# An adaLN block on one core: second LayerNorm turned by DMA, gated residual moved to the first down pass, prologue reordered

**Profiler page.** One profiled execution on the slowest core, in us unless ns is written; L12 is line 12 of the kernel. 1 busy time (PEld: TensorE's weight loads), 2 busy tenths in 40 slices (PEclk: granted clock), 3 DMA queues, 4 the chain that ended last, 5 costly groups with the idle time before them and its releaser, 6 DMA issues.

```text
span 904.7 us, 12513 instructions
## 1 busy us (share of the span) xinstructions
PE 862.5 (95%) x4050; PEld 409.8 (45%) x4050; DVE 506.3 (56%) x535; ACT 456.0 (50%) x528; POOL 216.9 (24%) x166
## 2 busy tenths in 40 slices
PE   2959799999999999999999999999999999999998
PEld 2833354444444444444444444454444444444443
DVE  4877856798988822288888537883222122212112
ACT  8869877887888800058888312234312311321320
POOL 2322541222222200022222212224312311320330
PEclk9968899999999999999999999999999999999999
DMA  8960602105543070022220413222001001001001
GB/s 297 340 104 25 185 1 70 43 28 133 116 107 88 0 128 0 28 78 70 71 70 0 163 35 105 70 87 87 0 24 46 0 16 54 0 12 58 0 0 46
DMA packets 36508, 63.02 MB, mean 70 GB/s; under 512 B 20720, under 2 KB 22640, under 8 KB 34816
## 3 DMA queue, kind: packets, MB, share of 16 engines
q1 hardware_dynamic: 36480, 62.65, 23.7%
HBM read 53.52 MB, written 4.93 MB: 65 GB/s over the span
## 4 chain that ended last, share of the span: by engine, by line
PE 75%; issue 11%; ACT 4%; DVE 4%; DMA 3%; POOL 1%; SPq 1%; POOLq 0%; DVEq 0%; ACTq 0%
PE bank L1152 21%; PE bank L966 13%; PE bank L968 13%; PE bank L967 13%; PE lora_bank L1169 11%; ACT dequant_region L456 2%; DMA z_region<-in_codes_m 2%; DVE dequant_region L640 1%; PE lora_bank L982 1%; DMA x_region<-in_wmod 1%; PE bank L953 1%; DMA down_weights_region<-in_scales_o 1%; ACT scratch_region L485 1%; DVE x_region L640 1%; PE lora_bank L1013 1%
## 5 line engine op out<-in xcount | busy, mean ns | idle before, releaser
L400 POOL TENSOR_TENSOR hidden_region<-scratch_region,hidden_region 128x512 f32 x112 | 142.0, 1268 | 505.8 <-ACT hidden_region L502 505.8
L1152 PE MATMUL bank<-x_region,dequant_region 128*128 (+1 forms) x896 | 194.2, 379 | 0.6 <-DVE scratch_region L835 0.6
L835 DVE SCALAR_TENSOR_TENSOR scratch_region<-bank,scratch_region 128x512 f32<-128x512 f32 x112 | 77.4, 691 | 193.5 <-PE bank L1152 146.1
L966 PE MATMUL bank<-x_region,weights_region 128*128 128x512 f16 x448 | 169.8, 379 | 2.0 <-DVE weights_region L686 2.0
L967 PE MATMUL bank<-x_region,weights_region 128*128 128x512 f16 x448 | 169.8, 379 | 0.0
L968 PE MATMUL bank<-x_region,weights_region 128*128 128x512 f16 x448 | 169.8, 379 | 0.0
L640 DVE SCALAR_TENSOR_TENSOR dequant_region<-dequant_region 128x1536 f32<-128x1536 f32 x70 | 154.2, 2203 | 3.1 <-ACT dequant_region L456 0.7
L502 ACT ACTIVATE hidden_region<-scratch_region 128x512 f32 (+1 forms) x112 | 70.5, 629 | 165.6 <-DVE scratch_region L835 165.5
L1152 PEld LDWEIGHTS bank<-x_region,dequant_region 128*128 x896 | 87.6, 98 | 106.3 <-issue 1.0
L456 ACT ACTIVATE dequant_region<-dequant_region 128x1536 f32<-128x1536 f32 (+1 forms) x68 | 105.5, 1555 | 0.0
L456 ACT ACTIVATE dequant_region<-z_region 128x1536 f32<-128x1536 int32 (+1 forms) x61 | 96.4, 1589 | 8.4 <-DMA z_region<-in_codes_m 6.0
(11 more groups left out here) (113 smaller groups left out, 833.7 us busy)
## 6 DMA issues: line engine op xcount, KB each, us to landing
dequant_region<-in_scales_m SPq DMA_DIRECT2D x28, 384.0 KB, 5.3
z_region<-in_codes_m SPq DMA_DIRECT2D x9, 768.0 KB, 6.8
z_region<-in_codes_a SPq DMA_DIRECT2D x4, 1024.0 KB, 7.8
z_region<-in_x SPq DMA_DIRECT2D x8, 512.0 KB, 6.7
weights_region<-in_x SPq DMA_DIRECT2D x8, 512.0 KB, 3.3
weights_region<-gates SPq DMA_DIRECT2D x16, 256.0 KB, 3.5
out<-weights_region SPq DMA_DIRECT2D x16, 256.0 KB, 2.0
down_weights_region<-in_codes_m SPq DMA_DIRECT2D x5, 768.0 KB, 6.5
```

The lines of the kernel that those rows point to most:

```text
L400: pool.tensor_tensor(dst[:, 1], hidden_row[:, s], dst[:, 0], ALU.subtract).then_inc(hid_lo, 1)
L835: dve.scalar_tensor_tensor(hidden_row[:, s], up_bank[s], scale, hidden_row[:, s], ALU.mult, ALU.mult)\
L966: pe.matmul(dst, lhs[0], rhs[0], start=first, stop=False)
L1152: last = pe.matmul(bk.rearrange("p (t n) -> p t n", t=4), F_gu[:, 2 * i + s, g, k * P:(k + 1) * P], h2T[:, bass.ds(4 * tg, 4), a, k], star ...
```

**Starting point.**

| what | value |
|---|---|
| median of 3 runs | 905.99 us (905.7 to 906.26) |
| profiled execution, its own time | 906.55 us |
| its span in the profile | 904.7 us |
| TensorE matmul (PE) busy | 862.5 us, 95% |
| VectorE (DVE) busy | 506.3 us, 56% |
| ScalarE (ACT) busy | 456.0 us, 50% |
| GpSimd (POOL) busy | 216.9 us, 24% |
| granted TensorE clock, mean | 0.981 |

**Task.**

```python
def _L0_attn_ref(x, ...):                    # weights: NF4[codes] * scales, plus lora
    q = _lin_lora(x, dequant(codes_attn[0]), ...)   # k, v alike
    attn = (q + k + v) / 3.0
    x1 = x + _lin_lora(attn, dequant(codes_attn[3]), ...)
    g, u = _lin_lora(x1, dequant(codes_gu[0]), ...), _lin_lora(x1, dequant(codes_gu[1]), ...)
    return x1 + _lin_lora(silu(g) * u, dequant(codes_down), ...)
def _L0_ffn_ref(x, W_gate, W_up, W_down):
    return (silu(x @ W_gate.T) * (x @ W_up.T)) @ W_down.T
mod = (silu(L0_c) @ L0_wmod).reshape(8, 6, 1, 512)
sa, ca, ga, sb, cb, gb = (mod[:, i] for i in range(6))
ga = (2 * (ga >= 0) - 1) * maximum(abs(ga), 0.25)   # gb alike
h = _layernorm(x) * (1 + ca) + sa
x = x + ga * _L0_attn_ref(h, ...)
h = _layernorm(x) * (1 + cb) + sb
x = x + gb * _L0_ffn_ref(h, ...)
```

**Change tried.**

- The second LayerNorm no longer uses TensorE or the modulation columns. VectorE subtracts the mean and multiplies by the modulation's scale row, multiplies by the deviation's inverse and adds its shift row, on token rows; ScalarE and GpSimd make the float16 halves, and a transposing DMA turns them.
- The modulation of the second LayerNorm and the two gates are made as rows in pairs (`mod_wide`), go through DRAM and come back broadcast to all partitions.
- The multiplication by the gate and the addition of the input rows are done on the first down pass's result; the second pass multiplies its own product by the gate and adds it. The input rows and gate rows of the first pass are loaded there, between the turned x1 tiles.
- In the prologue the order of loads, of LayerNorm pieces and of squares differs; `hmod1` has two buffers; VectorE modulates samples 5 and 7; the sum of unit 3 is split in three.

```diff
@@ -135,14 +138,20 @@
         qkvS = view(HID, 49152, f16, 2 * 2 * H).rearrange("p (s a n) -> p s a n", s=2, a=2)
         A_at = view(WTR, 0, f16, 4 * H)
         B_at = view(WTR, 4096, f16, 4 * H)
-        hmod1 = view(SR, 0, f32, 2 * H).rearrange("p (k n) -> p k n", k=KT)
-        rows = view(SR, 4096, f32, 2 * H).rearrange("p (j n) -> p j n", j=2)
+        hmod1 = [view(SR, 4096 * i, f32, 2 * H).rearrange("p (k n) -> p k n", k=KT) for i in range(2)]
 
 
         xr = view(WTR, 0, f32, 2 * H).rearrange("p (j n) -> p j n", j=2)
-        gateA = view(WTR, 4096, f32, H)
-        xn2 = view(SR, 0, f32, 2 * H).rearrange("p (j n) -> p j n", j=2)
-        hmod2 = view(SR, 4096, f32, 2 * H).rearrange("p (k n) -> p k n", k=KT)
+        gate0 = view(SR, 4096, f32, 2 * H).rearrange("p (s n) -> p s n", s=2)
+        gated = view(WTR, 0, f32, H)
+        gateA = view(WTR, 2048, f32, 2 * H).rearrange("p (s n) -> p s n", s=2)
+
+        hmod2 = view(SR, 0, f32, 2 * H).rearrange("p (j n) -> p j n", j=2)
+        halves = [[view(WTR, 6144, f16, 2 * H), view(LSH, 0, f16, 2 * H)],
+                  [view(SR, 4096, f16, 2 * H), view(SR, 6144, f16, 2 * H)]]
+        modB = view(DQ, MT * 2 * H * 2, f32, 2 * 2 * H).rearrange("p (s c n) -> p s c n", s=2, c=2)
+        mod_rows2 = view(HID, 53248, f32, H)
+        gate_rows = view(HID, 55296, f32, H)
         F_gu = view(DQ, 0, f16, MT * 2 * H).rearrange("p (m g n) -> p m g n", m=MT, g=2)
         F_d = view(WD, 0, f16, MT * H).rearrange("p (m n) -> p m n", m=MT)
         orow = view(WTR, 0, f32, 2 * H).rearrange("p (s n) -> p s n", s=2)
...
@@ -256,10 +273,11 @@
             sp.dma_start(csT.rearrange("p k b -> p (k b)"), cond).then_inc(cond_in, 16)
             load_codes_a(0)
             sp.dma_start(sc_q.rearrange("p t s -> p (t s)"), scales_qkv).then_inc(scq_in, 16)
+            sp.dma_start(lora_raw, lora).then_inc(lora_in, 16)
             load_scales_o(0, 1)
-            sp.dma_start(lora_raw, lora).then_inc(lora_in, 16)
+            load_wmod(0)
+            load_wmod(1)
             load_codes_a(1)
-            load_wmod(0)
             load_scales_o(1, 4)
...
             sp.wait_ge(lora_split, 2)
...
-            load_wmod(1)
...
@@ -291,19 +308,22 @@
             load_codes_a(3)
             load_x(4)
             load_x(5)
+            load_codes(0)
             sp.wait_ge(mod_done, 6)
             load_scales(0)
             load_scales(1)
-            load_codes(0)
             load_x(6)
...
+            def load_gate_row(dst, signal, c, b):
+                sp.dma_start(dst, gates_dram[c, b:b + 1].partition_broadcast(P).rearrange("p a n -> p (a n)"))\
+                    .then_inc(signal, 16)
+
+            def load_residual(i):
+
+                tt = (i + TT // 2) % TT
+                if i >= 2:
+                    sp.wait_ge(z_ready, i - 1)
+                sp.dma_start(xr[:, i % 2], x_rows[tt * P:(tt + 1) * P]).then_inc(xr_in[i % 2], 16)
+
+            for m in range(4, 8):
                 load_scales(m)
                 load_codes(m)
-                if m < 8:
-                    turn_x1(2 * m)
-                    turn_x1(2 * m + 1)
-                if m == 8:
-                    sp.wait_ge(lin_done, 4 + 9)
-                    sp.wait_ge(sq_ready, NS * 13)
-                    for tt in range(TT // 2):
-                        turn_x1(tt)
+                turn_x1(2 * m)
+                turn_x1(2 * m + 1)
+            load_scales(8)
+            load_codes(8)
+            load_scales(9)
+            sp.wait_ge(gates_out, 32)
+            load_gate_row(gate0[:, 0], gate0_in[0], 0, NB // 2)
+            load_gate_row(gate0[:, 1], gate0_in[1], 0, NB // 2 + 1)
+            sp.wait_ge(u_done, 4 * HALF)
+            load_residual(0)
+            load_residual(1)
+            sp.wait_ge(lin_done, 4 + 9)
+            sp.wait_ge(sq_ready, NS * 13)
+            for tt in range(TT // 2):
+                turn_x1(tt)
+            for i in range(2, TT):
+                if i >= 4 and i % 2 == 0:
+                    sp.wait_ge(z_gated, i - 2)
+                    load_gate_row(gate0[:, i // 2 % 2], gate0_in[i // 2 % 2], 0, (i // 2 + NB // 2) % NB)
+                load_residual(i)
+            load_codes(9)
+            for m in range(10, MT):
+                load_scales(m)
...
-            def load_residual(b):
-                wait(sp, x2_done, 2 * b)
-                sp.dma_start(xr[:, :, :], x_rows[bass.ds(b * SEQ, SEQ)].rearrange("(j p) n -> p j n", p=P))\
-                    .then_inc(xg_in, 16)
-                sp.dma_start(gateA[:, :], gates_dram[0, bass.ds(b, 1)].partition_broadcast(P)
-                             .rearrange("p a n -> p (a n)")).then_inc(xg_in, 16)
+            def load_mod(b):
+                if b >= 2:
+                    sp.wait_ge(shifted, 2 * (b - 1))
+                for c in range(2):
+                    sp.dma_start(modB[:, b % 2, c], gates_dram[2 + c, b:b + 1].partition_broadcast(P)
+                                 .rearrange("p a n -> p (a n)")).then_inc(modb_in[b % 2], 16)
+
+            def turn_h2(b):
+                for j in range(2):
+                    sp.wait_ge(h2_lo, 2 * b + j + 1)
+                    sp.dma_start(h2T[:, 2 * b + j].rearrange("p a k n -> p (a k) n"), halves[b % 2][j],
+                                 transpose=True).then_inc(turned[b % 2], 16)
 
             sp.wait_ge(gates_out, 32)
+            sp.wait_ge(rows2_out, 32)
+            load_mod(0)
+            load_mod(1)
             sp.wait_ge(u_done, 4 * MT)
-            load_residual(0)
-            with sp.Fori(1, NB) as b:
-                load_residual(b)
+            load_gate_row(gateA[:, 0], gateA_in[0], 0, 0)
...
             load_gate(0)
             with sp.Fori(0, 3) as tg:
                 store(tg)
@@ -368,6 +431,7 @@
...
-            def ln_normalise(c):
+            def ln_normalise(c, j):
 
...
-            def ln_first(c):
+            for c in range(2):
                 ln_power(c, 4)
-                ln_normalise(c)
-
-            ln_first(0)
-            ln_first(1)
...
-                ln_low(b, b, hT, hmod1)
+                ln_normalise(c, 0)
+                ln_normalise(c, 1)
+            for b in range(3):
+                ln_low(b, b, hT)
+            ln_power(2, 4)
+            ln_low(3, 3, hT)
+            ln_normalise(2, 0)
+            ln_normalise(2, 1)
+            ln_power(3, 4)
+            ln_low(4, 4, hT)
+            ln_normalise(3, 0)
+            ln_low(5, 5, hT)
+            ln_normalise(3, 1)
+            for b in range(6, NB):
+                ln_low(b, b, hT)
             with pool.Fori(0, HALF) as m:
                 mlp_tile(m, m)
             with pool.Fori(HALF, MT) as m:
                 mlp_tile(m, m - HALF)
 
-            ln_power(4, 2)
-            with pool.Fori(1, NB) as b:
+            def second_low(b):
+                rows2 = xr if b == NB - 1 else hmod2
+                for j in range(2):
+                    pool.wait_ge(h2_hi, 2 * b + j + 1)
+                    half = halves[b % 2][j]
+                    pool.tensor_tensor(half[:, H:2 * H], rows2[:, j], half[:, 0:H], ALU.subtract).then_inc(h2_lo, 1)
+
+            for b in range(NB - 1):
                 ln_power(4 + b, 2)
-                ln_low(NB + b - 1, b - 1, h2T, hmod2)
+                second_low(b)
...
-            def ln_modulate(L, b, kind, dst, hmod):
+            def ln_modulate(L, b):
                 act.wait_ge(ln_T, L + 1)
-                wait(act, ln_lo, L)
+                wait(act, ln_lo, L - 1)
                 for k in range(KT):
-                    last = act.activation(hmod[:, k], ln_bank(L)[k // 2][:, (k % 2) * SEQ:(k % 2 + 1) * SEQ],
-                                          ACT.Identity,
-                                          scale=modT[:, bass.ds(b, 1), kind + 4 + k],
-                                          bias=modT[:, bass.ds(b, 1), kind + k])
+                    last = act.activation(hmod1[L % 2][:, k], ln_bank(L)[k // 2][:, (k % 2) * SEQ:(k % 2 + 1) * SEQ],
+                                          ACT.Identity, scale=modT[:, b:b + 1, 4 + k], bias=modT[:, b:b + 1, k])
                 last.then_inc(ln_mod, 1)
+                ln_high(L, b)
+
+            def ln_high(L, b):
                 act.wait_ge(ln_mod, L + 1)
-                view4 = dst[:, bass.ds(2 * b, 2)].rearrange("p j a k n -> p a k j n")
-                act.activation(view4[:, 0], hmod.rearrange("p k (j n) -> p k j n", j=2), ACT.Copy).then_inc(ln_hi, 1)
+                view4 = hT[:, 2 * b:2 * b + 2].rearrange("p j a k n -> p a k j n")
+                act.activation(view4[:, 0], hmod1[L % 2].rearrange("p k (j n) -> p k j n", j=2), ACT.Copy)\
+                    .then_inc(ln_hi, 1)
 
...
+                    if i == 2 and u == 3:
+                        ln_modulate(1, 1)
+            for i in range(2):
                 square_m(0, 0, i, codesZ)
             attn_high(3)
-            for i in range(3, 5):
```

(204 more changed lines are left out.)

134 lines of the change are left out of this document (76 added, 58 removed).

**Estimate beforehand.** The prediction took TensorE to bound the kernel nearly everywhere after the prologue. It summed 8.5 us from the prologue and 3.5 us from tail and middle to 12 us, so 906 minus 12 gives 894 us, range 885 to 902.

**Effect.** Run time went down by 1.5%.

The changed kernel took 892.95 us (median of 4 runs, 890.1 to 893.45) against 905.85 us (905.16 to 906.26) for the kernel before in the same comparison: 12.9 us less, a ratio of 0.9852 with a 95% interval of 0.983 to 0.9874. The profiled execution has a span of 891.5 us, 13.2 us shorter than the 904.7 us of before.

The account below looks back on a forecast made before the run.

Parts of the forecast that it names:

- 8.5 us for the prologue: Prologue: 5 us from earlier modulation weights plus 4 us from the MLP's first codes, less 0.5 us for work moved behind.
- 3.5 us for the rest: Tail and middle: 7 us of transposes gone, less charges of 1.5 us, 1 us and 1 us; 3.5 us gained.
- 5 us from earlier modulation weights: Prologue: both modulation weights are asked for early, so the first attention unit was expected 5 us sooner.
- The codes' load, 4 us: Prologue: MLP's first codes load ahead of the gate rows, with one modulation less on ScalarE before the fold; 4 us gained.
- Transposes off TensorE, 7 us: Second LayerNorm: eight transposes for each of eight samples leave TensorE, 0.88 us a sample, 7 us gained.
- The first down pass, 1 us: First down pass: its input rows are queued behind eight turned tiles, 1 us lost.
- The strongest way to a slower kernel: First down pass starves at 16 tiles awaiting input rows: 1.5 us each, 24 us, time 918 us; slower given 0.07.
- After the last down product, 1.5 us: After the last down product: VectorE does two sums with rows instead of one normalisation, 1.5 us charged.
- Gate rows ahead of the first outputs, 1 us: Ahead of the first outputs: the last sample's turning and the gate rows come in series, 1 us lost.

**Why the prediction was right.**

The forecast of 894 us met 892.95 us, and its two sums, 8.5 us for the prologue and 3.5 us for the rest, met 9.35 us and 3.95 us in the profiles. Not every step holds, and that both sums came out so close is partly luck: in the prologue one term of 5 us had the wrong cause, and in the rest a loss of 4.7 us where 1 us was charged was made up by 2.3 us that were not forecast and by 1.5 us that were charged and not lost.

**The main cause.** The time fell by 12.9 us mainly because the attention units' sums reach the fold earlier; the second part is TensorE work that left the second down pass. The fold is the set of matmuls that multiplies one attention unit after the other into one matrix. Its last unit started at 94.78 us instead of 106.53 us, and 9.35 us of that lasted to the first MLP tile. TensorE's timeline, before and after:

```profile
106.53 0.23 PE L992 MATMUL bank<-constants_region 128*128 128x128 f16 x1 [0.58 <-DVE hidden_region L695]
```

```profile
94.78 0.23 PE L1121 MATMUL bank<-constants_region 128*128 128x128 f16 x1 [2.86 <-DVE hidden_region L791]
```

TensorE worked through its instructions in program order: before, its first fold stood until 53.4 us behind VectorE's small copy of modulation columns, which VectorE did behind the first product of unit 2, and ScalarE then stood 8.0 us for unit 1's sums behind that fold. With that one copy moved ahead and nothing else changed, the kernel before took 900.26 us instead of 905.37 us; in the changed kernel, with VectorE's step on the second LayerNorm's modulation rows put back behind the first product of unit 2, the time was 897.73 us instead of 892.95 us. With the statistics of samples 4 and 5 and the modulation of sample 2 put back ahead of the fold, it took 897.01 us. With the MLP's first codes loaded late again, 895.5 us. The three losses, 4.8, 4.1 and 2.6 us, add up to more than the 9.35 us, so they probably cover one another in part; no run undid two of them together. No run undid the second buffer of `hmod1`, VectorE's modulation of samples 5 and 7, or the split sum of unit 3 either.

Part of what this place of the step costs is TensorE's clock. The windows views of the first fold (12 matmuls; x14 counts two neighbours), before and after, show it at the lower of the clock's two levels (1.2 GHz, granted clock 0.50) and at the higher one (2.4 GHz, 1.00):

```profile
53.36:58.45 5.09, 5.09 (x12) 1.74 (x13) 5.02 (x11) 1.06 (x1) 2.02 (x1) 0.50 0.72 258
```

```profile
45.84:48.43 2.59, 2.59 (x14) 1.17 (x13) 2.59 (x3) 1.75 (x2) 0.00 (x0) 1.00 1.24 208
```

Before, TensorE had stood 4.8 us ahead of this fold; after, it went into it from other matmuls without a stop. With the step put back in the changed kernel TensorE stood 6.7 us and the fold took 4.98 us, again at the lower level. With the copy moved ahead in the kernel before it did not stand, yet its first nine matmuls of the fold still ran at the lower level, and the fold took 4.3 us, so the stop is not all that sets the clock there. The first fold ended 10.0 us earlier in the changed kernel (48.43 instead of 58.45 us), 2.5 us of it by the clock.

**The step that failed: 5 us from earlier modulation weights.** The prediction took TensorE's 17.1 us wait for its first weights and the second weights' landing at 24.1 us as time on the path. The first unit's sums came only 1.8 us earlier (35.77 instead of 37.59 us), since they then waited 2.9 us for the low-rank rows, and with the old order of the first loads the changed kernel took 891.29 us, no more than with the new. In place of these 5 us there was the copy, worth 5.1 us in the kernel before and 4.8 us in the changed one, which the prediction's own list of waits named (4.8 us behind VectorE's modulation columns) and which its sum left out. The total was right for a reason that was not given.

**The codes' load, 4 us: right in kind, its size not settled.** Put back late, it made ScalarE wait 5.7 us in the profiled execution, and the copy of unit 3's sums was 4.3 us late; by the medians it was worth 2.6 us, in an interval that touches that of the changed kernel. The prediction also named one LayerNorm modulation of ScalarE moved behind the fold; put back together with VectorE's statistics, which it did not name, it cost 4.1 us, and the trace puts that on VectorE.

**Transposes off TensorE, 7 us: right.** The second down pass went from 78.63 to 72.52 us, 6.1 us for seven samples, and the eighth sample's 0.88 us left the first group. The transposing DMAs hid behind 9.1 us of down product a sample.

**The first down pass, 1 us: mis-sized, it cost 4.7 us.** The prediction saw that input rows would stand behind eight turned x1 tiles (transposing DMAs). The sum needed their issue time: 1.33 us each on the SyncE queue, 10.9 us in one piece. VectorE stood 8.1 us for the third tile's rows, TensorE 2.8 us for its bank, and its granted clock then fell to the lower of its two levels (1.2 GHz, a mean of 0.71 over 322 to 326 us), which cost most of the other 1.9 us. With the turned tiles issued two at a time between the input rows, the pass took 72.6 us and the kernel 888.46 us. The strongest way to a slower kernel, a stall at each of the 16 tiles, did not come: past the piece, VectorE's work and the loads fitted inside the 4.53 us of each tile.

**After the last down product, 1.5 us: it cost nothing.** VectorE's two more row sums hid behind TensorE's first two tiles of the second MLP, and the 0.6 us wait of before went away. **Gate rows ahead of the first outputs, 1 us: right,** 1.2 us.

**Not forecast: 2.3 us in MLP tiles 0 to 6.** Before, TensorE waited 2.0 us for the weights of tile 3. SyncE's queue held the codes of tile 4 behind its stores of the gates, which waited for a second clamp at the end of tile 1. The queue's timeline of before (start, us, what):

```profile
207.65 0.36 SPq L305 DMA_DIRECT2D gates<-scratch_region  x1
...
210.11 0.38 SPq L234 DMA_DIRECT2D z_region<-in_codes_m  x1
```

and of the kernel after:

```profile
176.14 0.72 SPq L323 DMA_DIRECT2D gates<-hidden_region  x2
...
189.85 0.53 SPq L251 DMA_DIRECT2D z_region<-in_codes_m  x1
```

With both gates in one tile, one clamp serves both, the stores are issued 31 us earlier (22 us, counted from the first MLP tile), and the wait is gone. That the queue's wait is the cause is read from the traces; no run undid this alone.

**What to carry to other kernels.**

The longest wait on an engine's list need not be the one that costs: ask which later engine stood because of it, and try the cheapest single reordering in the old kernel. A small copy in the row of a busy engine can hold a whole stage when the consumer takes its work in program order, so put it right behind its producer. In a queue that issues DMAs one after the other, count the issue time of what stands ahead of an urgent load (here eight issues of 1.33 us), and interleave them.

**What was not expected of the hardware.**

- A transposing DMA costs the issuing queue far more than a plain one: 1.33 us in a row of eight against 0.33 to 0.58 us for input rows of 256 KB. In the kernel after, the data of these eight landed 3.4 us (median) after issue, plain input rows 2.6 us (median). The Trainium skill, in "Advanced Engine Details and Errata", section "X-Bar Transpose (TRN2)", says that on this chip transposing DMAs are as fast as regular ones. Here the landing differs by 0.8 us and the issuing by 1.0 us a DMA, and what stalled this kernel was the issuing, one behind the other:

```profile
306.71 10.90 SPq L329 DMA_TRANSPOSE z_region<-x_region  x8
```

- VectorE's and GpSimd's operations can stretch when they meet. In the kernel after, the last two products of unit 2 (1536 and 512 columns) took 4.67 us, where the same pair of unit 1 took 2.34 us. GpSimd was busy nearly all that time, as its rows show, ahead of VectorE's two:

```profile
58.91 7.17 POOL L453 TENSOR_SCALAR z_region<-z_region,constants_region 128x512 f32<-128x512 f32 x4
66.05 3.62 POOL L459 TENSOR_TENSOR hidden_region<-scratch_region,hidden_region 128x1024 f16<-128x1024 f32 x1
```

```profile
45.67 2.34 DVE L732 SCALAR_TENSOR_TENSOR x_region<-dequant_region,x_region 128x1536 f32<-128x1536 f32 x2
...
65.55 4.67 DVE L732 SCALAR_TENSOR_TENSOR x_region<-dequant_region,x_region 128x1536 f32<-128x1536 f32 x2
```

  The Trainium skill, "SBUF — State Buffer", section "SBUF: two separate sides", describes one port pair that VectorE (with two SBUF inputs) and GpSimd take in turns for a whole instruction. The trace agrees, and it is not always VectorE that pays: GpSimd's operation of 3.62 us above takes 2.13 us elsewhere, and while the four of 7.17 us ran (four like them took 3.02 us later), a VectorE product of 2048 columns kept its usual time:

```profile
59.05 2.28 DVE L732 SCALAR_TENSOR_TENSOR x_region<-dequant_region,x_region 128x2048 f32<-128x2048 f32 x1
```

```profile
111.05 3.02 POOL L453 TENSOR_SCALAR z_region<-z_region,constants_region 128x512 f32<-128x512 f32 x4
```

  In the profile with the codes late, two other products of VectorE (2048 columns) were the ones that stretched, to 4.03 and 4.04 us. Whether this has a part in the scatter of the runs (2.6 to 4.6 us for the changed kernel and its variants) was not tested.
- A short stop of TensorE can cost more than itself. After the 2.8 us wait in the first down pass the granted clock had a mean of 0.71 over 4 us, part of it at 1.2 GHz, and it fell likewise in three variants with this wait (means of 0.66 to 0.72 over 5 to 6 us); in the variant with the old load order the same wait of 2.9 us was followed by a clock of 1.00 (2.4 GHz), and the pass took 75.79 us instead of 77.20 us:

```profile
322.00:326.00 4.00, 3.32 (x11) 1.29 (x12) 3.72 (x6) 0.00 (x0) 0.00 (x0) 0.71 0.44 112
```

```profile
321.00:325.00 4.00, 3.04 (x15) 1.40 (x16) 3.69 (x7) 0.00 (x0) 0.00 (x0) 1.00 0.34 92
```
